# Adding the routed expert rows of batches 2 to 7 by transfers, and making twelve pieces of the combined weight during attention

### What does this kernel compute?

```python
x = x + tanh(g_xattn[0]) * L0_xattn(layernorm(x), ctx, ctx)
x = x + tanh(g_ffn[0]) * L0_ffn(layernorm(x), ...)        # sum over 8 chosen experts of each token
x = x + tanh(g_xattn[1]) * L1_xattn(layernorm(x), ctx, ctx, ...)
x = x + tanh(g_ffn[1]) * L1_ffn(layernorm(x), ...)

# L1_xattn, for each of 8 batches
q = heads(query @ Wq.T + bq); k = heads(key @ Wk.T + bk); v = heads(value @ Wv.T + bv)
scores = where(|i - j| <= 64, q @ k.T / sqrt(16), -inf)
out = (softmax(scores) @ v) @ Wo.T + bo
```

### Which lines change?

`PLAIN` goes from 4 to 2, so `add_fetched` serves batches 2 to 7, and queries are made at the early steps for all batches from 2 on. Twelve pieces (4 to 15) are loaded into the space of `HT` once the rows of batches 0 and 1 are added, and are split during attention, two in each of `attend(0)` to `attend(5)`. `keys_lo` and `values_lo` of the first batches go from GpSimd to VectorE. The score rows of batch 0 alternate between two pairs of banks. The floor row (48 matmuls and a VectorE instruction) goes from `attend(0)` to `attend(7)`.

```diff
-        PLAIN = 4
+        PLAIN = 2
+        def rows_bank(b, n):
+            return 6 if b == 0 and n % 2 else 2
+        def piece_at(b, n):
+            return 4 + 2 * b + n // 2 if b < 6 and n in (0, 2) else None
...
+        piece_room = [pc_raw[:, :], one(ew_raw[:, :, :])[:, 0:PW]] * 2 + \
+            [HT[:, n % 4 * 2 * PW:(n % 4 + 1) * 2 * PW].bitcast(F32) for n in range(4, PIECES)]
...  sync
-            load_piece(4, 4)
-            sp.wait_ge(ctx_split, 2)
-            for n in range(5, 12):
+            sp.wait_ge(z_added, 16 * PLAIN)
+            for n in range(4, PIECES):
                 load_piece(n, n - 3 if n >= 8 else 0)
...  gpsimd, attend
+                if b < 5:
+                    add_fetched(b + 3, 0, 2)
+                if b + 2 < B:
                     inverse_root(7 + b, 2 * b + 4, 2 * b + 6)
+                if b < 5:
+                    add_fetched(b + 3, 2, TOP_K)
...  gpsimd, ahead of the loop
             for g in range(1, 4):
                 fetch(1, g)
-            keys_lo(0)
-            values_lo(0, 0)
-            fetch(2, 0)
-            fetch(2, 1)
+            pool.wait_ge(added, NC)
+            add_fetched(2, 0, 5)
             inverse_root(6, 2, 4)
-            fetch(2, 2)
-            fetch(2, 3)
-            keys_lo(1)
+            add_fetched(2, 5, TOP_K)
...  scalar, attend
+                    if piece_at(b, n) is not None:
+                        piece_hi(piece_at(b, n))
...  vector, attend
+                    if piece_at(b, n - 1) is not None:
+                        piece_lo(piece_at(b, n - 1))
-                    if n == 6 and b == 0:
+                    if n == 3 and b == B - 1:
                         floor_row()
...  tensor, score_rows
+                elif b == 0:
+                    since(pe, max_done, n - 1)
...  tensor, attend
-                    if n == 5 and not later(b):
+                    if n == 0 and b == B - 1:
                         floor_rows()
```

More of the change, by code:

```diff
@@ L258, in two_layers @@
             [one(qa[:, :, :]).bitcast(F32)[:, n * EW:n * EW + EW] for n in range(2)]
-        piece_room = ([pc_raw[:, :], one(ew_raw[:, :, :])[:, 0:PW]] * 2
-                      + [one(ew_raw[:, :, :])[:, 0:PW]] + [flat(TM)[:, n * PW:n * PW + PW] for n in range(3)]
-                      + ([one(ew_raw[:, :, :])[:, 0:PW]] + [flat(TM)[:, n * PW:n * PW + PW] for n in range(3)]) * 2)
+        piece_room = [pc_raw[:, :], one(ew_raw[:, :, :])[:, 0:PW]] * 2 + \
+            [HT[:, n % 4 * 2 * PW:(n % 4 + 1) * 2 * PW].bitcast(F32) for n in range(4, PIECES)]
         def room_sem(n):
@@ L523, in _ @@
             load_piece(3, 2)
-            load_piece(4, 4)
-            sp.wait_ge(ctx_split, 2)
-            for n in range(5, 12):
+            sp.wait_ge(z_added, 16 * PLAIN)
+            for n in range(4, PIECES):
                 load_piece(n, n - 3 if n >= 8 else 0)
-            for n in range(12, PIECES):
-                load_piece(n, n - 3)
             def store_rows2(n):
@@ L711, in _ @@
                 fetch(0, g)
[L713 to L720, removed]
             def rows2_lo(n):
@@ L729, in attend @@
             def attend(b, par):
[L730 to L735, removed]
-                    inverse_root(7 + b, 2 * b + 4, 2 * b + 6)
[L737 to L742, removed]
+                if b < 5:
+                    add_fetched(b + 3, 0, 2)
+                if b + 2 < B:
+                    inverse_root(7 + b, 2 * b + 4, 2 * b + 6)
+                if b < 5:
+                    add_fetched(b + 3, 2, TOP_K)
                 if b == B - 2:
@@ L746, in attend @@
                     inverse_root(6 + B, FIRST_TILES, FFN_EARLY)
[L747 to L754, removed]
                 if b >= B - 2:
@@ L1099, in attend @@
                         rows2_hi(k)
+                        act.wait_ge(pc_split, PIECES)
                         turn_hi(turns[2], k, EARLY_BANK[k])
@@ L1113, in _ @@
             key(0, 1)
-            for n in range(4, 8):
-                piece_hi(n)
+            key(1, 0)
+            key(1, 1)
             values_hi(0, 0)
@@ L1119, in _ @@
             query(0)
-            for n in range(8, 12):
-                piece_hi(n)
             query_rows(1)
             query_turn_hi(1, 1)
-            for n in range(12, PIECES):
-                piece_hi(n)
             query(1)
-            key(1, 0)
-            key(1, 1)
-            act.wait_ge(pc_split, PIECES)
+            act.wait_ge(pc_split, 4)
             for b in range(B):
@@ L1642, in maxima @@
                 dve.wait_ge(rows_done, 8 * b + n + 1)
-                a = 2
+                a = rows_bank(b, n)
                 o = nm[:, qt, :].rearrange("p (j g) -> p j g", j=4)[:, 2 * jp:2 * jp + 2, 2 * gp:2 * gp + 2]
@@ L1775, in attend @@
                         keys_lo(b + 2)
-                    if n == 6 and b and within(b + 1):
+                    if n == 6 and within(b + 1):
                         values_lo(b + 1, 1 - par)
@@ L1812, in floor_row @@
                                                ALU.mult, ALU.add).then_inc(floor_added, 1)
-            for g in range(4):
-                add_rows(0, g)
-                piece_lo(4 + g)
+            add_rows(0, 0)
+            keys_lo(0)
+            values_out(0)
+            add_rows(0, 1)
+            add_rows(0, 2)
+            keys_lo(1)
+            values_lo(0, 0)
+            add_rows(0, 3)
             query_moments(0)
-            values_out(0)
             query_shift(0)
@@ L1825, in _ @@
                 maxima(0, n)
-                if n < 2:
-                    add_rows(1, 2 + n)
-                if n == 2:
+                if n == 1:
+                    add_rows(1, 2)
+                if n == 3:
+                    add_rows(1, 3)
+                if n == 4:
                     query_moments(1)
-                if n < 4:
-                    piece_lo(8 + n)
-                if n == 4:
+                if n == 6:
                     query_shift(1)
-                if n == 6:
-                    query_turn_lo(1, 1)
             part_maxima(0)
             turn_maxima(0)
-            for n in range(12, PIECES):
-                piece_lo(n)
+            query_turn_lo(1, 1)
             split_queries(1, 1)
-            dve.wait_ge(pc_split, PIECES)
+            dve.wait_ge(pc_split, 4)
             for t in P_lo[:3]:
@@ L2260, in project_queries @@
                     pe.wait_ge(x_added, b - 2)
-                    pe.wait_ge(floor_added, 1)
                 for half in range(2):
@@ L2302, in score_rows @@
                 for jj in range(2):
-                    nc.tensor.matmul(ps[:, 2 + jj, 0:2 * SPAN], identb[:, :], maskb[:, qt, :], start=True,
+                    nc.tensor.matmul(ps[:, a + jj, 0:2 * SPAN], identb[:, :], maskb[:, qt, :], start=True,
                                      stop=False, skip_group_check=True)
@@ L2308, in score_rows @@
                         last = nc.tensor.matmul(
-                            ps[:, 2 + jj, gg * SPAN:gg * SPAN + SPAN],
+                            ps[:, a + jj, gg * SPAN:gg * SPAN + SPAN],
                             by_group(qs[par])[sl, 2 * gp + gg, qt * P:qt * P + P],
@@ L2372, in project_out @@
                     pe.wait_ge(tk_done, 2 * min(b + 4, B))
-                if b == 0:
+                if b == B - 2:
                     pe.wait_ge(floor_added, 1)
@@ L2389, in floor_rows @@
                 pe.wait_ge(pc_split, PIECES)
-                pe.wait_ge(tk_done, 6)
+                pe.wait_ge(x_added, B - 2)
                 for n in range(2 * UB):
@@ L2508, in turn_maxima @@
                 if within(b + 1):
-                    pe.wait_ge(turns[1].lo_done, b + 2)
-                if isinstance(b, int) and b == B - 1:
-                    pe.wait_ge(turns[2].lo_done, 3)
+                    pe.wait_ge(turns[1].lo_done, b + 2 if b else 1)
                 for qt in range(2):
@@ L2574, in _ @@
             project_values(0)
+            pe.wait_ge(tk_done, 2)
+            project_keys(1, 0)
+            project_keys(1, 1)
             query_turn(0)
@@ L2578, in _ @@
             pe.wait_ge(tq_done, 1)
+            pe.wait_ge(tk_done, 4)
             for n in range(8):
                 score_rows(0, 0, n)
-                if n == 5:
-                    query_turn(1)
+            turn_maxima(0)
+            pe.wait_ge(nm_ready, 1)
+            query_turn(1)
             project_queries(1, 1)
-            turn_maxima(0)
-            project_keys(1, 0)
-            project_keys(1, 1)
             for b in range(B):
```

### What does the profiler show before the change?

One profiled execution on the slowest core, in us unless ns is written; L12 is line 12 of the kernel. 1 busy time (PEld: TensorE's weight loads), 2 busy tenths in 40 slices (PEclk: granted clock), 3 DMA queues, 4 the chain that ended last, 5 costly groups with the idle time before them and its releaser, 6 DMA issues.

```text
span 990.0 us, 22425 instructions
## 1 busy us (share of the span) xinstructions
PE 773.7 (78%) x7596; PEld 564.0 (57%) x7597; DVE 712.7 (72%) x1901; ACT 488.4 (49%) x772; POOL 513.9 (52%) x466
## 2 busy tenths in 40 slices
PE   5277178898888888732388979988996699999995
PEld 4134156777777777521045546555644476678884
DVE  6996787776676676565768778768777757857773
ACT  4577764555555555451265537654644532233331
POOL 4768607565576565156857678775011511316531
PEclk9568658999999999965578879987967899999998
DMA  7165505676656667765523334443000001212210
GB/s 278 32 208 159 160 2 169 173 259 175 178 158 181 171 173 140 123 205 163 150 70 76 55 49 60 60 65 49 2 12 23 33 2 43 86 40 79 83 48 22
DMA packets 59088, 104.29 MB, mean 105 GB/s; under 512 B 10177, under 2 KB 40897, under 8 KB 58881
## 3 DMA queue, kind: packets, MB, share of 16 engines
q0 software_dynamic: 22560, 47.47, 22.3%
q1 hardware_dynamic: 36448, 55.79, 17.4%
HBM read 73.34 MB, written 29.88 MB: 104 GB/s over the span
## 4 chain that ended last, share of the span: by engine, by line
PE 52%; DVE 20%; DMA 9%; issue 8%; POOL 5%; ACT 5%; SPq 0%; DVEq 0%; POOLq 0%; ACTq 0%
PE ps L2041 13%; PE ps L2042 12%; PE ps L2043 12%; DMA X<-y_rows,slot_of 5%; PE ps L2167 4%; PE ps L2192 3%; PE ps L2335 2%; POOL HT L693 2%; DVE X L1727 2%; DVE nm L1645 2%; PE ps L2303 2%; DMA qa<-h_rows,decs 2%; POOL X L703 1%; DVE ew_raw L1703 1%; PE ps L2325 1%
## 5 line engine op out<-in xcount | busy, mean ns | idle before, releaser
L680 POOL DMA_INDIRECT HT<-h_rows,decs x120 | 115.2, 960 | 100.1 <-DVE tops L1562 44.6
L703 POOL DMA_INDIRECT X<-y_rows,slot_of x64 | 107.1, 1673 | 29.9 <-DMA X<-y_rows,slot_of 21.9
L971 ACT ACTIVATE stage<-ps 128x1024 f16<-128x1024 f16 x80 | 81.8, 1022 | 60.4 <-PE ps L2167 60.1
L693 POOL DMA_INDIRECT HT<-y_rows,slot_of x64 | 67.4, 1053 | 49.8 <-DMA y_rows<-HT 29.0
L1536 DVE SCALAR_TENSOR_TENSOR prod<-ps,act_s 128x256 f32<-128x256 f32 x80 | 34.0, 424 | 81.0 <-ACT act_s L977 81.0
L1082 ACT ACTIVATE TM<-ps 128x768 f32<-128x768 f32 x64 | 51.7, 808 | 80.9 <-PE ps L2335 80.2
L2041 PE MATMUL ps<-big,stage 128*128 x320 | 88.0, 275 | 0.3 <-ACT stage L971 0.2
L1645 DVE TENSOR_REDUCE nm<-ps 128x4 f32<-128x768 f32 x64 | 61.0, 953 | 37.6 <-PE ps L2308 37.5
L2043 PE MATMUL ps<-big,stage 128*128 x320 | 88.0, 275 | 0.0
L2042 PE MATMUL ps<-big,stage 128*128 x320 | 88.0, 275 | 0.0
L2041 PE MATMUL ps<-big,H_hi 128*128 (+1 forms) x272 | 74.3, 273 | 4.9 <-DVE H_lo L1870 3.3
(11 more groups left out here) (424 smaller groups left out, 2528.3 us busy)
## 6 DMA issues: line engine op xcount, KB each, us to landing
y_rows<-HT SPq DMA_DIRECT2D x80, 256.0 KB, 2.4
ew_raw<-in_wexp SPq DMA_DIRECT2D x14, 384.0 KB, 3.7
qa<-in_wexp SPq DMA_DIRECT2D x13, 384.0 KB, 3.5
TM<-in_wrest SPq DMA_DIRECT2D x9, 480.0 KB, 3.9
pc_raw<-in_wexp SPq DMA_DIRECT2D x7, 384.0 KB, 4.0
ew_raw<-in_wrest SPq DMA_DIRECT2D x5, 480.0 KB, 4.1
TM<-in_ctx SPq DMA_DIRECT2D x4, 512.0 KB, 8.3
X<-in_x SPq DMA_DIRECT2D x4, 512.0 KB, 8.9
```

The source lines that it names most:

```text
L680: nc.gpsimd.indirect_dma_start(out=G[s % BODY][:, HROW * j:HROW * j + HROW].bitcast(I32), out_offset=None, in_=h_rows, in_offset=bass.Indi ...
L693: nc.gpsimd.indirect_dma_start(out=Z[:, (g // 2) * TOP_K + k, :], out_offset=None, in_=y_rows, in_offset=bass.IndirectOffsetOnAxis(ap=slot ...
L703: nc.gpsimd.indirect_dma_start(out=X[:, t, :], out_offset=None, in_=y_rows, in_offset=bass.IndirectOffsetOnAxis(ap=slot_of[:, t * TOP_K + ...
L971: nc.scalar.activation(gT[:, q % 2, :], ps16[q % 2], ACT.Copy).then_inc(gt_done, 1)
```

### What were the times without the change?

| | before |
|---|---|
| time, median of 3 runs | 993.13 us (991.7 to 994.1) |
| time of the profiled execution | 991.75 us |
| span of its profile | 990.0 us |
| PE busy | 773.7 us (78%) |
| DVE busy | 712.7 us (72%) |
| POOL busy | 513.9 us (52%) |
| ACT busy | 488.4 us (49%) |
| chain that ended last | PE 52%, DVE 20%, DMA 9%, issue 8%, POOL 5%, ACT 5% |

### Did it help?

Slower: a run takes 0.94% more time than it did.

| | before | after |
|---|---|---|
| median | 992.41 us (4 runs) | 1003.98 us (4 runs) |
| ratio, with its 95% interval | | 1.0094 [1.006, 1.0129] |
| span of the profiled execution | 990.0 us | 1003.8 us |
| PE / DVE busy | 773.7 / 712.7 us | 778.6 / 700.1 us |

The change makes the kernel slower by 11.6 us by the medians and by 9.3 us by the ratio (interval 6 to 13 us). The forecast was 989 us, 4 us faster, and the range ended at 998 us. The profiled execution of the changed kernel was the slowest of its four.

What follows compares the result with a forecast made beforehand. The prediction took GpSimd's adding transfers to bound mid-attention, with compute of the last batches setting the end. Batch 6's root 6 us earlier, less 3 us for the floor row, plus 1 us at batch 7's root gave 989 us, range 980 to 998.

Steps and rivals of the forecast that it cites:

- The middle of attention is bound by GpSimd's adding transfers: Mid-attention, between the inverse roots at 632.99 and 668.25 us: the chain runs through GpSimd's 16 transfers per batch, not compute.
- The transfers begin at about 477 us: GpSimd's adding transfers begin when batch 1's last gather is issued, at about 477 us instead of 538.37 us.
- 35.3 us for each batch of transfers: Attention's middle: the 16 adding transfers of one batch take 35.3 us between inverse roots, the pace assumed after the change.
- Batch 6's root at 662 us, 6 us earlier: Batch 6's inverse root, behind 5 batches and 4 transfers from 477 us: 662 us against 668.25 us.
- Attention starts about 10 us earlier: Ahead of the loop: faster maxima of batch 0 (some 8 us less) and twelve splits moved away start attention about 10 us earlier.
- The splits just fit in the loop: VectorE in attention's loop: two splits, 2.3 us a batch, in six batches should just fit at 35.3 us a batch.
- 1 us from batch 7's root, no longer behind 8 transfers: End of attention: batch 7's root no longer stands behind 8 transfers of the next batch, winning 1 us more.
- The floor row costs 5.3 us, of which 3 count: Last batch, where no transfer hides them: the floor row's 48 matmuls take 5.3 us, 3 us expected to count.
- The strongest way to a slower end: Splits make VectorE bound every batch, 2.3 us more in batches 2 to 5, plus the whole floor row: 1001.6 us.

### Why was the prediction wrong?

A ratio here is the time over that of the kernel before on the same chip.

**Main cause.** The change makes the kernel 11.6 us slower (1003.98 us against 992.41 us; ratio 1.0094, which is 9.3 us). The main reason is that the 12 loads of weight pieces now run beside the adding transfers, which are the path of attention up to batch 7's inverse root: with the loads cut to 16 of 960 columns the loss is gone (ratio 1.0003, 9 us less). The second is that the floor row's 48 matmuls now run in the last batch, where TensorE's work is awaited: that move alone, in the kernel before, costs 5.0 us (ratio 1.005). Behind batch 7's root, the profiled kernels with the floor row in the last batch took 292.6 to 296.1 us, those with it in the first 289.5 and 290.2 us. Against these two stands what the rest of the change wins, a few us: with the loads cut, batch 7's root came at 696.88 us instead of 699.77 us. With the loads ahead of attention and the floor row in the first batch, as before, the kernel takes what it took before (991.19 us against 993.23 us, ratio 0.9997); that kernel has its splits ahead of attention too. The earlier start of the transfers (477.14 us instead of 538.37 us, 61 us) is nearly used up by the two batches more that they serve. That the small gain is what brings the two prices, 14 us, down to the loss is read from single profiles and not shown by times.

**"The middle of attention is bound by GpSimd's adding transfers": right.** With half of these transfers left out the changed kernel took 965.48 us (ratio 0.9725), and a batch took 32.6 us instead of 37 to 38 us.

**"The transfers begin at about 477 us": right**, 477.14 us.

**"35.3 us for each batch of transfers": the step that failed.** It was read from a stretch of the kernel before in which no piece was loaded, and carried over to one into which the change itself puts loads of 480 KB. In the changed kernel the four batches up to batch 6's root took 38.4, 38.4, 37.4 and 35.8 us, with two, two, two and one load in them; with the loads cut they took 34.9, 34.6, 36.4 and 35.1 us, which is the forecast's pace. From batch 2's root to batch 7's it took 181.8 us, with the loads cut 172.7 us, and GpSimd's waits for landings in it fell from 31.6 to 22.4 us. The Trainium skill says in "DMA: Bandwidth & Descriptors", "Issuing engines are not separate DMA queues", that transfers started by different engines run on the same 16 DMA engines and interleave. This case's trace agrees: beside four loads, three adding transfers took 7.1 us to land instead of 3.8 us. The diff moves the loads there, and the forecast never priced them.

**"Batch 6's root at 662 us, 6 us earlier": wrong.** It came at 676.6 us (reckoned from its end, as the chain does), against 668.25 us before, 8.3 us later. The sum of the term was 5 batches and 4 transfers, 185 us from 477 us on; it took 199.4 us. The four batches of the last paragraph make 8.9 us of the difference (150.1 us instead of 141.2). The first part, up to batch 2's root, makes 5.3 us: 49.4 us instead of 44.1. There one landing took 7.8 us under the first four loads, and GpSimd waited 4.58 us for VectorE's statistics of batch 2.

**"Attention starts about 10 us earlier": wrong**, the first exponential came at 516.4 us instead of 509.8 us. The splits had left VectorE, the first two maxima came 1.2 us apart as forecast (476.28 and 477.47 us), seven of the eight were done by 487.8 us, and batch 1's statistics were ready at about 486 us. But the inverse root they need stood behind ten transfers in GpSimd's program, and came at 500.84 us, while VectorE sat idle 14.36 us. The forecast took work off VectorE and did not follow the next thing that VectorE waits for. It was right that an earlier start would mostly meet the transfers sooner: with that root behind 4 transfers the first exponential came at 501.1 us, and the ratio fell from 1.0094 to 1.0069, 2.5 us, inside the noise.

**"The splits just fit in the loop": right in the main.** With half of the transfers left out and the splits whole a batch took 32.6 us, below the transfers' pace. Cutting the splits to 16 of 960 columns won 2.9 us by the ratio, not shown apart from zero.

**"1 us from batch 7's root, no longer behind 8 transfers": nothing came of it.** From batch 6's root to batch 7's it took 31.5 us before and 31.7 us after. Before, GpSimd had sat idle 14.26 us ahead of that root, waiting for VectorE, so no transfer in its program held it back.

**"The floor row costs 5.3 us, of which 3 count": mis-sized.** It measured 5.0 us when moved alone, with an interval of 1.7 to 8.3 us; in that kernel's trace two exponentials around it are 5.4 us further apart than before. In the changed kernel its 48 matmuls took from 766.96 to 774.27 us, 7.3 us, since the first 20 or so of them stand 0.21 us apart and only the rest 0.11 us. TensorE's timeline of the changed kernel shows one of each:

```profile
767.57 0.42 PE L2018 MATMUL ps<-big,floor_hi 128*128 128x256 f16 x1
...
772.20 0.27 PE L2020 MATMUL ps<-big,floor_lo 128*128 128x256 f16 x1
772.30 0.27 PE L2018 MATMUL ps<-big,floor_hi 128*128 128x256 f16 x1
```

The granted clock goes with it. These rows for stretches of the changed kernel (start to end, length, then busy us and counts of PE, PEld, DVE, ACT and POOL, granted clock, DMA share, GB/s) show 0.50, the level of 1.2 GHz, from 760 us on, where TensorE was busy 4.13 of 6.90 us, and through the first matmuls. It is 1.00, the level of 2.4 GHz, in the later ones, after TensorE had worked without a gap from 767 us on:

```profile
760.00:766.90 6.90, 4.13 (x79) 2.91 (x78) 6.70 (x17) 0.08 (x1) 0.00 (x0) 0.50 0.10 38
767.00:769.00 2.00, 2.00 (x12) 1.44 (x11) 1.90 (x11) 0.81 (x1) 0.49 (x1) 0.50 0.00 0
769.00:771.00 2.00, 2.00 (x12) 1.38 (x11) 0.71 (x3) 0.00 (x0) 0.43 (x1) 0.50 0.03 8
771.40:774.20 2.80, 2.80 (x28) 2.51 (x27) 0.00 (x0) 0.00 (x0) 0.00 (x0) 1.00 0.00 0
```

The strongest way to a slower end was given as 1001.6 us, near the measured 1003.98 us, but that is luck: its mechanism was wrong. It had VectorE's splits as the bound of each batch; the bound was the transfers, slowed by the loads. Its other term, the whole floor row, was right in size.

### What carries over to other kernels?

A pace read from a trace holds for what ran beside it there: when a change moves loads into a stretch whose path is a series of dependent transfers, price the DMA engines that they share first, here 9 us for 12 loads of 480 KB. When in-order engines trade work, follow the one small instruction that others wait for: an inverse root of 1 us behind ten transfers kept VectorE idle for 14 us. And work taken out of a stretch that is bound by something else gains nothing there, but costs in full where it is put if that place has no cover.

### What did the hardware show?

The median of landings barely tells of contention: 3.9 us with the loads beside the adding transfers, 3.8 us with the loads cut. Yet the stretch from batch 2's root to batch 7's, with 76 such transfers, grew by 9 us. The slowest landing (7.8 against 5.2 us) and GpSimd's waits of over 1 us do tell: nine of them, 15.9 us in all, against one of 1.54 us. In the kernel with the loads ahead of attention there were three, 5.4 us in all. The sum of all its waits for landings tells less: in the stretch it was 31.6 us with the loads, 22.4 us with them cut, but 30.0 us with them ahead of attention, where the stretch was as short (172.0 us). Issuing a transfer cost GpSimd 1.55 us in the median in all of them.

In the changed kernel's last batch TensorE ran the first 20 or so of the floor row's matmuls at 0.21 us each and the others at 0.11 us, though it had no gap within them. The granted clock was 0.50 in the first and 1.00 in the others, and 0.50 already in the 6.9 us ahead of them, in which TensorE was busy 4.13 us.
